# Expert layer of a decoder: the answers' store behind the loads of the next expert but one, and high and low parts of the down weights in one product

## The chip, the cores and the metric

The kernel runs on one core of one Trainium2 chip. The metric is device time in microseconds (us), from the start to the end of one execution; lower is better. Before the change the median of three runs is 3141.9 us (3138.22 to 3142.24).

## The reference

Two decoder layers on x of 32 x 256 tokens with 256 features. Each layer adds self-attention, cross-attention to a context and a feed-forward part, each on a layer-normed x. The change touches only the feed-forward part of layer 0, a mixture of 16 experts of which each token uses one, with room for 512 tokens in each:

```python
score = softmax(xf @ Wg + bg); gate = max(score); idx = argmax(score)
buf[idx, pos] = xf                                  # 16 experts x 512 tokens x 256
h = relu(einsum('ecd,edh->ech', buf, W1) + b1)      # 256 -> 1024
y = einsum('ech,ehd->ecd', h, W2) + b2              # 1024 -> 256
out = y[idx, pos] * gate
```

All inputs and outputs are float32.

## The kernel before

The kernel is written for the five engines by hand. Each engine has its own program, in a fixed order, and the programs meet at semaphores. The phases follow one another: attention of layer 0 and the routing, the experts (phase c), then the parts of layer 1. An engine executes strictly in the order written, so a wait holds back all that is written behind it. That holds for SyncE too, whose program is a list of DMA issues with waits between them.

In phase c each expert's 1024 hidden features are eight blocks of 128 (MC = 8), so there are 128 blocks, n = 0 to 127, and n // 8 is the expert. TensorE does per block (`pe_phase_c`):

- up products (`pe_c_up`, L2041): 128 hidden features for 512 tokens, into bank 0 or 1. To keep float32 accuracy, weights and tokens are each split into a high part and a low part, the rest; three of the four products are made, each over two halves of the 256 features, so there are six products of 512 columns.
- in the fourth block of an expert, the transposes of the next expert's tokens (`pe_c_turn`, L1967), eight of 128 x 128, into banks 2 and 3;
- down products (`pe_c_down`, L2078 and L2081) of the block three earlier (LAG = 3): for each of four groups of 128 tokens the high hidden part times the high and the low part of the down weights, then the low hidden part times the high part. These are twelve products of 256 columns. They add up in banks 4 to 7 over the eight blocks of an expert.

ScalarE copies the high parts of the weights (L2006 up, L2020 down) and of the tokens (L1976) and makes the hidden block twice (L2050, L2057). GpSimd subtracts to get the low parts of the weights (L2012, L2026). VectorE makes the low parts of the hidden block (L2064) and of the tokens (L1983) and, once an expert's last down block is through, adds the bias b2 to each of the four banks and writes the answers `ex_y` (`dve_c_out`, L2091). Between these it prepares the weights of the last feed-forward part in small steps (L1743 to L1768), one or two per block. The first down block of an expert waits for the banks until the answers of the expert before are out:

```python
    c.bank_out[4 + q] = (s.y, QC * e + q + 1)
```

SyncE (`sp_phase_c`) issues for each expert the load of its tokens (L1947), up weights (L1908) with bias (L1909), down weights (L1915) with bias (L1916), and the store of its answers (L2099; the last expert's in two halves, L2102 and L2104). The load of the tokens waits until the tile's old contents are transposed; the load of the down weights waits for the answers of the expert two before, since the bias tile is shared. All four weight loads of an expert raise one semaphore, and ScalarE's first copy of a weight piece waits for all four.

```python
    for e in range(E):
        if e + 1 < E:
            sp_c_load(c, d, queue[e + 1], e + 1)
```

Of the kernel before, what the change touches and what calls it, by code (L numbers as in the profile page):

```python
# [7 lines left out]
F32 = mybir.dt.float32  # L8
F32R = mybir.dt.float32r
# [3 lines left out]
ALU = mybir.AluOpType  # L13
ACT = mybir.ActivationFunctionType
AX = mybir.AxisListType

P = 128
B = 32
S = 256
D = 256  # L20
# [5 lines left out]
E = 16  # L26
# [1861 lines left out]
QC, MC = CAP // P, FH // P  # L1888
# [32 lines left out]
LAG = 3  # L1921


def setup_c(c):
    r = c.ex = Box()
    r.x, r.y = c.sb("ex_x", [P, QC, D]), c.sb("ex_y", [P, QC, D])
    r.w1, r.w2 = ([t[:, :].rearrange("p (k n) -> p k n", k=n) for t in ring] for ring, n in ((c.w1, KC), (c.w2, MC)))
    r.b1, r.b2 = c.b1, c.b2
    r.x_high, r.x_low = c.ring("ex_xh", 2, [P, KC, CAP], F32R), c.ring("ex_xl", 2, [P, KC, CAP], F32R)
    r.w1_high, r.w1_low = c.ring("ex_w1h", 2, [P, KC, 2 * P], F32R), c.ring("ex_w1l", 2, [P, KC, 2 * P], F32R)  # L1930
    r.w2_high, r.w2_low = c.ring("ex_w2h", 2, [P, 2, D], F32R), c.ring("ex_w2l", 2, [P, 2, D], F32R)
    r.hid = c.ring("ex_h", 2, [P, CAP])
    r.high, r.low = c.ring("ex_hh", LAG + 1, [P, CAP], F32R), c.ring("ex_hl", LAG + 1, [P, CAP], F32R)
    s = r.s = Box()
    s.x_in, s.w_in = c.sem("ex_x_in", 16 * E), c.w_in
    s.turned, s.x_high, s.x_low = c.sem("ex_xT", 2 * E), c.sem("ex_xh", 2 * E), c.sem("ex_xl", 2 * E)
    s.w1_high, s.w1_low = c.sem("ex_w1_high", PIECES), c.sem("ex_w1_low", PIECES)
    s.w2_high, s.w2_low = c.sem("ex_w2_high", PIECES), c.sem("ex_w2_low", PIECES)
    s.up, s.high, s.hid, s.low = (c.sem("ex_" + n, BLOCKS) for n in ("up", "high", "hid", "low"))
    s.down, s.y, s.y_out = c.sem("ex_down", BLOCKS), c.sem("ex_y", 4 * E), c.sem("ex_y_out", 16 * E)  # L1940
    s.y_last = c.sem("ex_y_last", 16)


def sp_c_x(c, queue, e):
# [17 lines left out]
def pe_c_turn(c, e, k):  # L1962
    s, r, bank = c.ex.s, c.ex, 2 + k
    c.pe.wait_ge(s.x_in, 16 * (e + 1))
    c.pe.wait_ge(*c.bank_out[bank])
    for q in range(QC):
        m = c.nc.tensor.transpose(c.banks[bank][:, q * P:(q + 1) * P], r.x[:, q, k * P:(k + 1) * P], c.consts.ident[:, :])  # L1967
    m.then_inc(s.turned, 1)
    c.bank_out[bank] = (s.x_low, 2 * e + k + 1)


def act_c_x_high(c, e, k):
    s = c.ex.s
    c.act.wait_ge(s.turned, 2 * e + k + 1)
    c.act.wait_ge(s.up, MC * (e - 1))
    c.nc.scalar.activation(c.ex.x_high[e % 2][:, k, :], c.banks[2 + k][:, :], ACT.Copy).then_inc(s.x_high, 1)  # L1976
# [15 lines left out]
def down_piece(r, j):  # L1992
    e, at = j // (MC // 2) % 2, j % (MC // 2)
    return r.w2[e][:, 2 * at:2 * (at + 1), :]


def loaded(j):
    e = j // (MC // 2)
    return e % 2, 64 * (e // 2 + 1)
# [16 lines left out]
def act_c_down_high(c, j):  # L2016
    s, r, (par, count) = c.ex.s, c.ex, loaded(j)
    c.act.wait_ge(s.w_in[par], count)
    c.act.wait_ge(s.down, 2 * (j - 1))
    c.nc.scalar.activation(r.w2_high[j % 2][:, :, :], down_piece(r, j), ACT.Copy).then_inc(s.w2_high, 1)  # L2020


def pool_c_down_low(c, j):
    s, r = c.ex.s, c.ex
    c.pool.wait_ge(s.w2_high, j + 1)
    c.nc.gpsimd.tensor_tensor(r.w2_low[j % 2][:, :, :], down_piece(r, j), r.w2_high[j % 2].bitcast(F32)[:, :, :],  # L2026
                              ALU.subtract).then_inc(s.w2_low, 1)


def pe_c_up(c, n):  # L2030

    s, r, bank = c.ex.s, c.ex, n % 2
    e, m1 = divmod(n, MC)
    c.pe.wait_ge(s.x_low, 2 * e + 2)
    c.pe.wait_ge(s.w1_low, n // 2 + 1)
    c.pe.wait_ge(*c.bank_out[bank])
    w, x = (r.w1_high[n // 2 % 2], r.w1_low[n // 2 % 2]), (r.x_high[e % 2], r.x_low[e % 2])
    cols = slice(m1 % 2 * P, (m1 % 2 + 1) * P)
    for i, (a, b) in enumerate(((0, 0), (0, 1), (1, 0))):
        for k in range(KC):  # L2040
            m = c.nc.tensor.matmul(c.banks[bank][:, :], w[a][:, k, cols], x[b][:, k, :], start=(i + k == 0), stop=(i + k == 3))  # L2041
    m.then_inc(s.up, 1)
    c.bank_out[bank] = (s.hid, n + 1)
# [23 lines left out]
def pe_c_down(c, n):  # L2067

    s, r, at = c.ex.s, c.ex, n % (LAG + 1)
    e, m1 = divmod(n, MC)  # L2070
    w = r.w2_high[n // 2 % 2][:, m1 % 2, :], r.w2_low[n // 2 % 2][:, m1 % 2, :]
    c.pe.wait_ge(s.high, n + 1)
    c.pe.wait_ge(s.w2_low, n // 2 + 1)
    for q in range(QC):
        if m1 == 0:
            c.pe.wait_ge(*c.bank_out[4 + q])
        for b in range(2):
            c.nc.tensor.matmul(c.banks[4 + q][:, 0:D], r.high[at][:, q * P:(q + 1) * P], w[b], start=(m1 + b == 0), stop=False)  # L2078
    c.pe.wait_ge(s.low, n + 1)
    for q in range(QC):  # L2080
        m = c.nc.tensor.matmul(c.banks[4 + q][:, 0:D], r.low[at][:, q * P:(q + 1) * P], w[0], start=False, stop=(m1 == MC - 1))  # L2081
    m.then_inc(s.down, 1)
    for q in range(QC):
        c.bank_out[4 + q] = (s.y, QC * e + q + 1)


def dve_c_out(c, e, q):
    s, r = c.ex.s, c.ex
    c.dve.wait_ge(s.down, MC * (e + 1))
    c.dve.wait_ge(s.y_out, 16 * e)  # L2090
    c.nc.vector.tensor_tensor(r.y[:, q, :], c.banks[4 + q][:, 0:D], r.b2[e % 2][:, :], ALU.add).then_inc(s.y, 1)  # L2091


def sp_c_out(c, answer, e):

    s, y = c.ex.s, c.ex.y
    if e < E - 1:
        c.sp.wait_ge(s.y, QC * (e + 1))
        c.nc.sync.dma_start(answer, y[:, :, :]).then_inc(s.y_out, 16)  # L2099
    else:  # L2100
        c.sp.wait_ge(s.y, QC * e + 2)
        c.nc.sync.dma_start(answer[:, 0:2, :], y[:, 0:2, :]).then_inc(s.y_out, 16)  # L2102
        c.sp.wait_ge(s.y, QC * (e + 1))
        c.nc.sync.dma_start(answer[:, 2:4, :], y[:, 2:4, :]).then_inc(s.y_last, 16)  # L2104


def pe_phase_c(c):
    for k in range(KC):
        pe_c_turn(c, 0, k)
    for n in range(BLOCKS + LAG):  # L2110
        if n < BLOCKS:
            pe_c_up(c, n)
        if n % MC == 3 and n // MC + 1 < E:
            for k in range(KC):
                pe_c_turn(c, n // MC + 1, k)
        if n == 4 * MC + 5:
            pe_positions(c)
        if n >= LAG:
            pe_c_down(c, n - LAG)
    for n in range(TURNS):  # L2120
        pe_weights(c, n)


def act_phase_c(c):
    for k in range(KC):
        act_c_x_high(c, 0, k)
    act_c_up_high(c, 0)
    for n in range(BLOCKS):
        if n % 2 == 0 and n // 2 + 1 < PIECES:
            act_c_up_high(c, n // 2 + 1)  # L2130
        if n % 2 == 1:
            act_c_down_high(c, n // 2)
        act_c_high(c, n)
        act_c_hidden(c, n)
        if n % MC == 4 and n // MC + 1 < E:
            for k in range(KC):
                act_c_x_high(c, n // MC + 1, k)
        if n == 4 * MC + 6:
            act_positions(c)
    for n in range(TURNS):  # L2140
        act_weights(c, n)


def dve_phase_c(c):
    for k in range(KC):
        dve_c_x_low(c, 0, k)
    steps = 10 * SLICES
    for n in range(BLOCKS + LAG):
        if n < BLOCKS:
            dve_c_low(c, n)  # L2150
        if n % MC == 4 and n // MC + 1 < E:
            for k in range(KC):
                dve_c_x_low(c, n // MC + 1, k)
        if n >= MC + LAG - 1 and (n - LAG + 1) % MC == 0:
            for q in range(QC):
                dve_c_out(c, (n - LAG + 1) // MC - 1, q)
        for step in range(steps * (n - MC) // (BLOCKS - 2 * MC), steps * (n + 1 - MC) // (BLOCKS - 2 * MC)):
            if 0 <= step < steps:
                dve_weights(c, step)
# [11 lines left out]
def sp_phase_c(c, d):  # L2171
    queue, answer = (d[n].rearrange("(e c p) d -> e p c d", e=E, p=P) for n in ("queue", "expert_out"))
    sp_c_load(c, d, queue[0], 0)
# [3 lines that stand above are left out]
        if e == 0:  # L2177
            sp_positions(c, d)
            sp_weights(c, d)
        if e == E - 2:  # L2180
            sp_d_first(c, d)
        sp_c_out(c, answer[e], e)
    c.sp.wait_ge(c.ex.s.y_out, 16 * E)
    c.sp.wait_ge(c.ex.s.y_last, 16)

# [906 lines left out]
```

## Time and profile before

| | |
|---|---|
| median of 3 runs | 3141.9 us |
| profiled execution, its own time | 3153.42 us |
| span of its trace | 3151.7 us |
| mean granted clock of TensorE | 0.966 |
| busy share: TensorE, VectorE, ScalarE, GpSimd | 92%, 76%, 63%, 48% |
| the expert phase on TensorE, first up to last down product | 1317.3 to 1817.8 us |

All times in the views are us from the start of the span. A busy share is an average over stages with different limits; for this change only the expert phase counts, about a sixth of the span. PE is TensorE's matmul, PEld its weight load, DVE is VectorE, ACT ScalarE, POOL GpSimd, SP SyncE, and SPq its queue of DMA issues. The granted clock is 1.00 at 2.4 GHz and 0.50 at 1.2 GHz.

### The profile page before, as it was taken

The page shows a single profiled execution, that of the slowest core. Times are in us where ns is not written, and L with a number is a line of the kernel's source. Part 1 is how long each engine was busy: PE and PEld are TensorE (multiplying, and loading weights), DVE is VectorE, ACT ScalarE, POOL GpSimd, SP SyncE. Part 2 cuts the span into 40 slices and gives each one's busy share as a digit, 9 for nine tenths or more (in the row PEclk, how much of TensorE's full clock was granted, in tenths as well). Part 3 has the DMA queues.
Part 4 walks back from the last instruction along what each step waited for, and adds up shares of the span by engine and source line. Part 5 has one row for each costly group of instructions (what it writes and reads, how often), then busy time and mean ns, then how long its engine had stood idle before and what let it go on. Part 6 is the DMA issues. An engine that isn't in the chain of part 4 may idle for free. (4 is left out here: it accounts for less than half of the span.)

```text
span 3151.7 us, 58593 instructions
## 1 busy us (share of the span) xinstructions
PE 2900.5 (92%) x21366; PEld 2133.3 (68%) x21366; DVE 2400.4 (76%) x5069; ACT 1980.9 (63%) x3574; POOL 1499.4 (48%) x2051
## 2 busy tenths in 40 slices
PE   6899999999999999778878889799999999999998
PEld 3666666666666667667767766577777777777766
DVE  4788888888888876354545478479899899898886
ACT  5788888888888874344545534356556556556553
POOL 4477777777777763332323364123333333333332
PEclk8999999999999999898888989899999999999999
DMA  8987777888877774623232354653553554454330
GB/s 156 159 115 125 111 107 113 116 115 115 122 113 107 107 104 106 202 97 112 84 126 84 118 156 141 151 124 72 82 89 69 82 89 69 82 89 67 60 52 18
DMA packets 303535, 331.00 MB, mean 105 GB/s; under 512 B 36534, under 2 KB 280102, under 8 KB 303248
## 3 DMA queue, kind: packets, MB, share of 16 engines
q1 hardware_dynamic: 288848, 303.19, 52.4%
q0 software_dynamic: 6144, 15.68, 2.1%
q10 hardware_dynamic: 8256, 8.39, 0.8%
q8 instruction: 170, 2.79, 0.4%
q14 instruction: 117, 0.96, 0.1%
HBM read 110.60 MB, written 65.08 MB: 56 GB/s over the span
## 5 line engine op out<-in xcount | busy, mean ns | idle before, releaser
L655 DVE TENSOR_REDUCE xa_mx<-bank 128x2 f32<-128x512 f32 x1024 | 663.6, 685 | 157.7 <-PE bank L645 151.0
L734 ACT ACTIVATE xa_p<-bank 128x512 f32<-128x512 f32 x1024 | 567.8, 600 | 280.4 <-PE bank L724 260.2
L2064 DVE TENSOR_TENSOR ex_hl<-ex_h,ex_hh 128x512 fp32r<-128x512 f32 x128 | 91.1, 711 | 251.1 <-ACT ex_h L2057 250.7
L1085 ACT ACTIVATE xa_p<-bank 128x384 f32<-128x384 f32 x512 | 231.1, 495 | 67.0 <-PE bank L1073 63.6
L753 PE MATMUL bank<-xa_p,xa_v 128*32 128x256 f32 x4096 | 268.5, 385 | 5.0 <-DVE xa_p L743 4.1
L1094 POOL TENSOR_SCALAR_AFFINE_SELECT xa_p<-xa_p 128x256 f32<-128x256 f32 x512 | 204.5, 424 | 82.8 <-ACT xa_p L1085 82.6
L2050 ACT ACTIVATE ex_hh<-bank,ex_b 128x512 fp32r<-128x512 f32 x128 | 88.1, 688 | 241.9 <-PE bank L2041 241.0
L645 PE MATMUL bank<-xa_ks,xa_qs 96*128 96x256 bf16 x1024 | 189.8, 277 | 32.7 <-DMA xa_qs<-xa_pq 17.8
L2026 POOL TENSOR_TENSOR ex_w2l<-ex_w,ex_w2h 128x512 fp32r<-128x512 f32 x64 | 83.4, 1303 | 264.6 <-ACT ex_w2h L2020 264.6
L743 DVE TENSOR_SCALAR xa_p<-xa_p 128x1024 f32<-128x1024 f32 x256 | 185.1, 744 | 26.5 <-ACT xa_p L734 26.5
L1766 POOL TENSOR_TENSOR fp_v<-fp_v,fp_p 128x1408 f32<-128x1408 f32 x31 | 98.6, 3179 | 210.3 <-DVE fp_v L1757 210.3
L724 PE MATMUL bank<-ex_w,xa_ks 99*128 99x256 bf16 x1024 | 186.6, 274 | 6.5 <-ACT xa_p L734 1.3
L724 PE MATMUL bank<-xa_qs,xa_ks 99*128 99x256 bf16 x1024 | 173.2, 274 | 19.9 <-DMA xa_qs<-xa_row 13.6
L753 PEld LDWEIGHTS bank<-xa_p,xa_v 128*32 128x32 f32 x4096 | 111.7, 109 | 104.8 <-issue 35.4
L645 PE MATMUL bank<-xa_ks,ex_w 96*128 96x256 bf16 x1024 | 176.2, 273 | 4.2 <-DVE xa_mx L655 2.6
L2672 PE MATMUL bank<-ff_wg,fe_xnt 128*128 128x352 f32 x512 | 173.9, 463 | 0.7 <-ACT fe_xnt L2665 0.7
L2672 PE MATMUL bank<-ff_wu,fe_xnt 128*128 128x352 f32 x512 | 172.2, 463 | 0.6 <-ACT fe_g L2690 0.6
L615 PE MATMUL bank<-ff_wd,fe_ht 128*128 128x256 f32 x744 | 165.6, 379 | 0.0
L1073 PE MATMUL bank<-ex_w 96*128 96x256 f16 (+1 forms) x1024 | 154.3, 250 | 5.9 <-ACT xa_p L1085 5.2
L615 PEld LDWEIGHTS bank<-ff_wd,fe_ht 128*128 128x128 f32 x744 | 141.3, 190 | 24.2
L1036 POOL TENSOR_TENSOR ra_parts<-ra_sine,ra_parts 128x512 f16<-128x512 f32 x128 | 145.3, 1155 | 15.9 <-ACT ra_parts L1028 15.9
L645 PEld LDWEIGHTS bank<-xa_ks,xa_qs 96*128 96x128 bf16 x1024 | 78.7, 98 | 104.9 <-DVE xa_mx L655 62.5
(320 smaller groups left out, 7661.2 us busy)
## 6 DMA issues: line engine op xcount, KB each, us to landing
ex_w<-ra_parts SPq DMA_DIRECT2D x384, 128.0 KB, 4.6
xa_ks<-xa_pk SPq DMA_DIRECT2D x384, 128.0 KB, 4.8
ex_w<-in_L_ffn_W SPq DMA_DIRECT2D x32, 1024.0 KB, 7.0
xa_qs<-xa_pq SPq DMA_DIRECT2D x192, 128.0 KB, 6.7
ex_w<-xa_pq SPq DMA_DIRECT2D x192, 128.0 KB, 4.3
ra_x<-in_x SPq DMA_DIRECT2D x32, 256.0 KB, 9.7
xa_ctx<-in_ctx_t SPq DMA_DIRECT2D x64, 128.0 KB
queue<-zeros ACTq DMA_DIRECT2D x4, 2048.0 KB, 11.3
```

Of the source, the lines that this page charges most:

```text
L615: m = c.nc.tensor.matmul(ps[:, tc * D:(tc + 1) * D], left[:, k, tc * P:(tc + 1) * P], right[:, k, :], start=(k == 0), stop=(k == chunks - 1))
L645: m = c.nc.tensor.matmul(ps[:, tc * S:(tc + 1) * S], c.xa.q_stack[par][0:STACK3, h, tc * P:(tc + 1) * P], c.xa.k_stack[par][0:STACK3, h, : ...
L655: c.nc.vector.tensor_reduce(c.xa.row_max[:, :, n], halves(c.banks[2 + n % 2]), AX.X, ALU.max).then_inc(s.max_taken, 1)
L724: m = c.nc.tensor.matmul(ps[:, kc * S:(kc + 1) * S], c.xa.k_stack[par][:, h, kc * P:(kc + 1) * P], c.xa.q_stack[par][:, h, :], start=True, ...
L734: c.nc.scalar.activation(c.xa.p_beside[:, n // 2 % 4, :, n % 2, :], halves(c.banks[n % 2]), ACT.Exp, scale=SCALE).then_inc(s.exp, 1)
L743: c.nc.vector.tensor_scalar(p, p, 1.0, math.exp(-DEPTH), ALU.min, ALU.max).then_inc(s.clipped, 1)
L753: m = c.nc.tensor.matmul(bank[WIDE * quad:WIDE * quad + WIDE, at + q0:at + S], v[:, kc, 4 * g + quad, :], p(4 * g + quad, kc), start=(kc = ...
L1036: c.nc.gpsimd.tensor_tensor(r.parts[:, kind, 1, which], r.sine[:, kind, which], r.parts[:, kind, 0, which], ALU.subtract).then_inc(s.low, 1)
L1073: m = c.nc.tensor.matmul(ps[:, kc * S:kc * S + S - kc * P], r.k_stack[par][:, h, kc * P:(kc + 1) * P], r.q_stack[par][:, h, kc * P:S], sta ...
L1085: c.nc.scalar.activation(c.xa.p_after[:, n // 2 % 4, n % 2, 0:S + P], c.banks[n % 2][:, 0:S + P], ACT.Exp, scale=1.0 / math.sqrt(2.0 * DH) ...
L1094: c.nc.gpsimd.affine_select(out=diagonal, in_=diagonal, compare_op=ALU.is_ge, fill=0.0, base=0, pattern=[[0, TC], [1, P]], channel_multipl ...
L2672: m = c.nc.tensor.matmul(c.banks[bank][:, 0:HALF], c.ff.xn_t[:, k, tc * P:(tc + 1) * P], w[:, k, cols], start=(k == 0), stop=(k == KC - 1))
```

## The change

Three things change, all in phase c.

1. SyncE: in the loop over the experts the store of expert e-1 stands where that of e stood, behind the loads of e+1. The store of the last expert follows after the loop.
2. The high and low parts of the down weights lie side by side in one tile `ex_w2s`. In the down block one product of 512 columns takes the place of two of 256: the high hidden part times both parts, into all 512 columns of the bank. The product of the low hidden part stays at 256 columns and goes into the left half. The answer is then the sum of the left half, the right half and the bias. VectorE makes it in two steps, left half plus bias (L2091) and right half added to that (`dve_c_out_low`, L2097); a bank is free after the second. The steps of the four banks are interleaved.
3. The transposes of the next tokens stand in the fifth block of an expert instead of the fourth, with what ScalarE and VectorE do to their results one block later too, and so does a small piece of layer 1 (`pe_positions`).

```diff
-    r.w2_high, r.w2_low = c.ring("ex_w2h", 2, [P, 2, D], F32R), c.ring("ex_w2l", 2, [P, 2, D], F32R)
+    r.w2_both = c.ring("ex_w2s", 2, [P, 2, 2, D], F32R)
...
-        for b in range(2):
-            c.nc.tensor.matmul(c.banks[4 + q][:, 0:D], r.high[at][:, q * P:(q + 1) * P], w[b], start=(m1 + b == 0), stop=False)
+        c.nc.tensor.matmul(c.banks[4 + q][:, :], r.high[at][:, q * P:(q + 1) * P], w[:, m1 % 2, :, :].rearrange("p a n -> p (a n)"),
+                           start=(m1 == 0), stop=False)
...
-    c.nc.vector.tensor_tensor(r.y[:, q, :], c.banks[4 + q][:, 0:D], r.b2[e % 2][:, :], ALU.add).then_inc(s.y, 1)
+    c.nc.vector.tensor_tensor(r.y[:, q, :], c.banks[4 + q][:, 0:D], r.b2[e % 2][:, :], ALU.add).then_inc(s.y_part, 1)
+
+
+def dve_c_out_low(c, e, q):
+    s, r = c.ex.s, c.ex
+    c.dve.wait_ge(s.y_part, QC * e + q + 1)
+    c.nc.vector.tensor_tensor(r.y[:, q, :], c.banks[4 + q][:, D:2 * D], r.y[:, q, :], ALU.add).then_inc(s.y, 1)
...
-        if n % MC == 3 and n // MC + 1 < E:
+        if n % MC == 4 and n // MC + 1 < E:
             for k in range(KC):
                 pe_c_turn(c, n // MC + 1, k)
...
             for q in range(QC):
                 dve_c_out(c, (n - LAG + 1) // MC - 1, q)
+                if q:
+                    dve_c_out_low(c, (n - LAG + 1) // MC - 1, q - 1)
+            dve_c_out_low(c, (n - LAG + 1) // MC - 1, QC - 1)
...
-        sp_c_out(c, answer[e], e)
+        if e:
+            sp_c_out(c, answer[e - 1], e - 1)
+    sp_c_out(c, answer[E - 1], E - 1)
```

The order on TensorE at a change of expert, from the last down block of expert 0 to the first down block of expert 1 and the up products after it. Before, with `ex_x` the next tokens, `ex_hh` and `ex_hl` the hidden parts:

```order
L2081 MATMUL bank<-ex_w2h,ex_hl 128x256 x4
L2041 MATMUL bank<-ex_xh,ex_w1h 128x512 x2
L2041 MATMUL bank<-ex_xl,ex_w1h 128x512 x2
L2041 MATMUL bank<-ex_xh,ex_w1l 128x512 x2
L1967 MATMUL bank<-ident,ex_x 128x128 x8
L2078 MATMUL bank<-ex_w2h,ex_hh 128x256
L2078 MATMUL bank<-ex_w2l,ex_hh 128x256
```

With the change:

```order
L2077 MATMUL bank<-ex_w2s,ex_hh 128x512 x4
L2081 MATMUL bank<-ex_w2s,ex_hl 128x256 x4
L2041 MATMUL bank<-ex_xh,ex_w1h 128x512 x2
L2041 MATMUL bank<-ex_xl,ex_w1h 128x512 x2
L2041 MATMUL bank<-ex_xh,ex_w1l 128x512 x2
L1967 MATMUL bank<-ident,ex_x 128x128 x8
L2077 MATMUL bank<-ex_w2s,ex_hh 128x512 x4
L2081 MATMUL bank<-ex_w2s,ex_hl 128x256 x4
```

The first down block of the new expert, the first two rows there, now stands ahead of the transposes. On VectorE the same change of expert:

```order
 L2064 TENSOR_TENSOR ex_hl<-ex_h,ex_hh 128x512
-L2091 TENSOR_TENSOR ex_y<-bank,ex_b 128x256 x4
+L2091 TENSOR_TENSOR ex_y<-bank,ex_b 128x256 x2
+L2097 TENSOR_TENSOR ex_y<-bank,ex_y 128x256
+L2091 TENSOR_TENSOR ex_y<-bank,ex_b 128x256
+L2097 TENSOR_TENSOR ex_y<-bank,ex_y 128x256
+L2091 TENSOR_TENSOR ex_y<-bank,ex_b 128x256
+L2097 TENSOR_TENSOR ex_y<-bank,ex_y 128x256 x2
 L1747 RECIPROCAL fp_i<-fp_s 128x16
```

Four operations become eight, and each bank is read twice. On SyncE, from the last weight load of layer 1 on, before:

```order
L1833 DMA wx_Wv<-in_L_xattn_Wv 64x256
L2099 DMA expert_out<-ex_y 128x4x256
L1947 DMA ex_x<-queue 128x4x256
L1908 DMA ex_w<-in_L_ffn_W 128x2x1024
L1909 DMA ex_b<-in_L_ffn_b 128x8
L1915 DMA ex_w<-in_L_ffn_W 128x8x256
L1916 DMA ex_b<-in_L_ffn_b 128x256
L2099 DMA expert_out<-ex_y 128x4x256
```

With the change:

```order
L1833 DMA wx_Wv<-in_L_xattn_Wv 64x256
L1947 DMA ex_x<-queue 128x4x256
L1908 DMA ex_w<-in_L_ffn_W 128x2x1024
L1909 DMA ex_b<-in_L_ffn_b 128x8
L1915 DMA ex_w<-in_L_ffn_W 128x8x256
L1916 DMA ex_b<-in_L_ffn_b 128x256
L2105 DMA expert_out<-ex_y 128x4x256
L1947 DMA ex_x<-queue 128x4x256
```

The first store moves behind the five loads of expert 2.

## Rows read from the trace of the kernel before


**Rows 1.** waits of the expert stretch, 1317 to 1820: us in total, times, longest

```profile
PE bank L1967 <- DMA ex_x<-queue: 90.0, 14, 7.3
```

**Rows 2.** SyncE's own waits in the same stretch, same columns

```profile
SPq L2099 <- DVE ex_y L2091: 391.5, 15, 29.2
```

**Rows 3.** timeline of all engines, 1347 to 1362: start us, us, engine, line

```profile
1347.66 0.63 PE L2041 MATMUL bank<-ex_xh,ex_w1h 128*128 128x512 f32 x2
...
1348.34 1.41 DVE L2091 TENSOR_TENSOR ex_y<-bank,ex_b 128x256 f32<-128x256 f32 x4
...
1349.78 0.38 SPq L2099 DMA_DIRECT2D expert_out<-ex_y  x1
...
1350.20 0.51 SPq L1947 DMA_DIRECT2D ex_x<-queue  x1
...
1352.45 0.63 SPq L1915 DMA_DIRECT2D ex_w<-in_L_ffn_W  x1
1353.12 2.34 SPq L1916 DMA_DIRECT2D ex_b<-in_L_ffn_b  x1
...
1355.97 1.97 PE L1967 MATMUL bank<-ident,ex_x 128*128 128x128 f32 x8 [6.75 <-DMA ex_x<-queue]
...
1360.30 0.64 PE L2041 MATMUL bank<-ex_xh,ex_w1h 128*128 128x512 f32 x2
```

**Rows 4.** window: length, busy us (instructions) of PE, PEld, DVE, ACT, POOL, granted clock, DMA share, GB/s

```profile
1354.00:1355.00 1.00, 0.00 (x0) 0.00 (x0) 0.00 (x0) 0.00 (x0) 0.00 (x0) 0.50 0.98 332
```

**Rows 5.** timeline of TensorE, 1322 to 1329

```profile
1325.62 1.03 PE L1967 MATMUL bank<-ident,ex_x 128*128 128x128 f32 x8
...
1327.92 0.63 PE L2041 MATMUL bank<-ex_xh,ex_w1h 128*128 128x512 f32 x2
```

**Rows 6.** timeline of TensorE, 1772 to 1782

```profile
1774.68 1.97 PE L1967 MATMUL bank<-ident,ex_x 128*128 128x128 f32 x8 [6.61 <-DMA ex_x<-queue]
...
1779.02 1.05 PE L2041 MATMUL bank<-ex_xh,ex_w1h 128*128 128x512 f32 x2
```

**Rows 7.** timeline of TensorE, 1784 to 1822

```profile
1785.16 0.63 PE L2041 MATMUL bank<-ex_xh,ex_w1h 128*128 128x512 f32 x2
...
1786.55 0.28 PE L2078 MATMUL bank<-ex_w2h,ex_hh 128*128 128x256 f32 x1
...
1787.98 0.63 PE L2041 MATMUL bank<-ex_xh,ex_w1h 128*128 128x512 f32 x2
...
1800.64 0.28 PE L2078 MATMUL bank<-ex_w2h,ex_hh 128*128 128x256 f32 x1
...
1801.41 0.38 PE L2078 MATMUL bank<-ex_w2h,ex_hh 128*128 128x256 f32 x1
...
1802.22 0.63 PE L2041 MATMUL bank<-ex_xh,ex_w1h 128*128 128x512 f32 x2
```

**Rows 8.** timeline of VectorE, 1796 to 1806

```profile
1799.93 1.41 DVE L2091 TENSOR_TENSOR ex_y<-bank,ex_b 128x256 f32<-128x256 f32 x4
```

**Rows 9.** groups by line, expert stretch: busy us, mean ns, idle before

```profile
L2012 POOL TENSOR_TENSOR ex_w1l<-ex_w,ex_w1h 128x512 fp32r<-128x512 f32 x64 | 84.0, 1314 | 82.4 <-ACT ex_w1h L2006 82.4
...
L2006 ACT ACTIVATE ex_w1h<-ex_w 128x512 fp32r<-128x512 f32 x62 | 39.1, 630 | 0.0
...
L2091 DVE TENSOR_TENSOR ex_y<-bank,ex_b 128x256 f32<-128x256 f32 x64 | 22.6, 418 | 3.8 <-PE bank L2081 3.8
```

**Rows 10.** DMA issues, 1348 to 1380: KB each, median us to landing

```profile
ex_x<-queue SPq DMA_DIRECT2D x1, 512.0 KB, 5.7
ex_b<-in_L_ffn_b SPq DMA_DIRECT2D x1, 128.0 KB, 8.7
```

**Rows 11.** windows of 2 us in a later stage, columns as in rows 4

```profile
1994.00:1996.00 2.00, 0.85 (x4) 0.40 (x3) 0.00 (x0) 1.09 (x2) 0.00 (x0) 1.00 1.13 123
...
2000.00:2002.00 2.00, 1.39 (x9) 0.70 (x9) 2.00 (x5) 0.54 (x2) 0.00 (x0) 1.00 0.41 157
2002.00:2004.00 2.00, 2.00 (x6) 1.56 (x5) 1.97 (x6) 0.63 (x1) 0.03 (x1) 0.50 0.74 232
```

More of the change, by code:

```diff
@@ L1940, in setup_c @@
     s.down, s.y, s.y_out = c.sem("ex_down", BLOCKS), c.sem("ex_y", 4 * E), c.sem("ex_y_out", 16 * E)
-    s.y_last = c.sem("ex_y_last", 16)
+    s.y_last, s.y_part = c.sem("ex_y_last", 16), c.sem("ex_y_part", 4 * E)
 def sp_c_x(c, queue, e):
@@ L2019, in act_c_down_high @@
     c.act.wait_ge(s.down, 2 * (j - 1))
-    c.nc.scalar.activation(r.w2_high[j % 2][:, :, :], down_piece(r, j), ACT.Copy).then_inc(s.w2_high, 1)
+    c.nc.scalar.activation(r.w2_both[j % 2][:, :, 0, :], down_piece(r, j), ACT.Copy).then_inc(s.w2_high, 1)
 def pool_c_down_low(c, j):
@@ L2025, in pool_c_down_low @@
     c.pool.wait_ge(s.w2_high, j + 1)
-    c.nc.gpsimd.tensor_tensor(r.w2_low[j % 2][:, :, :], down_piece(r, j), r.w2_high[j % 2].bitcast(F32)[:, :, :],
+    c.nc.gpsimd.tensor_tensor(r.w2_both[j % 2][:, :, 1, :], down_piece(r, j), r.w2_both[j % 2].bitcast(F32)[:, :, 0, :],
                               ALU.subtract).then_inc(s.w2_low, 1)
@@ L2070, in pe_c_down @@
     e, m1 = divmod(n, MC)
-    w = r.w2_high[n // 2 % 2][:, m1 % 2, :], r.w2_low[n // 2 % 2][:, m1 % 2, :]
+    w = r.w2_both[n // 2 % 2]
     c.pe.wait_ge(s.high, n + 1)
@@ L2076, in pe_c_down @@
             c.pe.wait_ge(*c.bank_out[4 + q])
-        for b in range(2):
-            c.nc.tensor.matmul(c.banks[4 + q][:, 0:D], r.high[at][:, q * P:(q + 1) * P], w[b], start=(m1 + b == 0), stop=False)
+        c.nc.tensor.matmul(c.banks[4 + q][:, :], r.high[at][:, q * P:(q + 1) * P], w[:, m1 % 2, :, :].rearrange("p a n -> p (a n)"),
+                           start=(m1 == 0), stop=False)
     c.pe.wait_ge(s.low, n + 1)
     for q in range(QC):
-        m = c.nc.tensor.matmul(c.banks[4 + q][:, 0:D], r.low[at][:, q * P:(q + 1) * P], w[0], start=False, stop=(m1 == MC - 1))
+        m = c.nc.tensor.matmul(c.banks[4 + q][:, 0:D], r.low[at][:, q * P:(q + 1) * P], w[:, m1 % 2, 0, :], start=False, stop=(m1 == MC - 1))
     m.then_inc(s.down, 1)
@@ L2112, in pe_phase_c @@
             pe_c_up(c, n)
-        if n % MC == 3 and n // MC + 1 < E:
+        if n % MC == 4 and n // MC + 1 < E:
             for k in range(KC):
                 pe_c_turn(c, n // MC + 1, k)
-        if n == 4 * MC + 5:
+        if n == 4 * MC + 6:
             pe_positions(c)
@@ L2134, in act_phase_c @@
         act_c_hidden(c, n)
-        if n % MC == 4 and n // MC + 1 < E:
+        if n % MC == 5 and n // MC + 1 < E:
             for k in range(KC):
                 act_c_x_high(c, n // MC + 1, k)
-        if n == 4 * MC + 6:
+        if n == 4 * MC + 7:
             act_positions(c)
@@ L2150, in dve_phase_c @@
             dve_c_low(c, n)
-        if n % MC == 4 and n // MC + 1 < E:
+        if n % MC == 5 and n // MC + 1 < E:
             for k in range(KC):
```

## The prediction

> **What bounds the kernel now.** I read the waits of the expert stretch first, then the timeline of one change of expert, then the clock, then a block without any wait. TensorE is the engine to look at: in the whole stretch it has only one wait that costs anything, and that one is new in every expert from the third on. Fourteen times it stands before the transposes of the next expert's tokens (L1967) until their load has landed, 90.0 us in all [rows 1]. The load is late because SyncE holds it back: its queue spends 391.5 us at the wait of the store (L2099) for the answers [rows 2], and the loads of the next expert but one stand behind that store. Rows 3 show it at the first change. I call t = 0 the moment when the last down product of the old expert is through and the next up product starts (1347.66). VectorE adds the answers from 0.68 to 2.09, the store is issued at 2.12, the tokens at 2.54, the down weights at 4.79, their bias at 5.46. The transposes wait for the tokens until 8.31, and the next up products start only at 12.64.
>
> The wait costs more than itself. While TensorE stands, the granted clock falls to 0.50, that is 1.2 GHz [rows 4], and the transposes and the down block after it run at that level. From the transposes to the next up product the first change takes 4.33 us [rows 3], the last 4.34 [rows 6]; the fourteen lie between 3.7 and 4.3, mean 4.16. The one change whose tokens were there in time takes 2.30 at 2.4 GHz [rows 5]. So 14 x 1.86 = 26.0 us go to the low clock, and 2.4 more because in five of them the next two up products still take 1.05 instead of 0.63 [rows 6, 5].
>
> **What a block costs.** Without waits six up products of 512 columns take 1.39 us, 0.232 each, and twelve down products of 256 columns 1.43, 0.119 each [rows 7]. The weight loads beside them are hidden in both.
>
> **The change, part by part.**
>
> *Store behind the loads.* The tokens of expert e+1 now stand behind the store of e-2, not of e-1, so SyncE can issue them as soon as those of e are transposed. That is t = 6.6 of one change; with the 5.7 us that such a load took to land [rows 10] they are there at 12.3, and they are needed a whole expert later, near t = 30. The wait goes in full: **-90.0**, and with it the low clock: **-28.4**.
>
> *One product of 512 columns.* Per block eight products of 256 (0.954) become four of 512. I price these by the up products, which have the same type, width and a new weight load each: 0.927. That is -0.027 a block, times 128: **-3.4**. The bounds are 0 and about -6 (no gain, and twice as much if a fixed cost per product is larger than the rows show). The Trainium skill (TensorE: Matmul & The Clock Gate, section Back-to-back issue gap) puts the spacing of isolated matmuls at the columns over 2.4 GHz plus 2.5 ns. By that rule, an estimate, a merged pair saves 2.5 ns and the term would be -1.3; the spacings here are wider than its figures, so I stay with the rows.
>
> *Answers in two steps.* VectorE now does eight operations where it did four. The four take 1.41 us with 0.418 each [rows 8, 9], so they start every 0.33. I take the same for L2097, which reads one bank and one tile as L2091 does. The order is b0 b1 a0 b2 a1 b3 a2 a3, so a bank is free after the third, fifth, seventh and eighth: 1.08, 1.74, 2.40 and 2.73 after the start.
>
> This matters because of the third part: the transposes move from the fourth block of an expert to the fifth. Until now they stood between the end of the old expert and the first down product of the new one, which writes the same four banks. Now the first down block comes straight after the up products. The trace has this case once, at the last expert, which has no next tokens to turn: the additions start at 1799.93 [rows 8], the down products at 1800.64, 0.71 later; the fourth addition ends at 1801.34 and the first product into its bank, at 1801.41, is drawn out to 0.38, which puts the hand-over at about 0.17; the block takes 1.58 instead of 1.43 [rows 7]. With eight operations the banks are handed over 1.25, 1.91, 2.57 and 2.90 after the start. The products stand at each one; the last runs from 2.90, and the four products of the low part follow: 2.90 + 0.23 + 0.48 = 3.61. Without waits it would be 0.71 + 0.93 + 0.48 = 2.12. So each change of expert gets a **new wait of 1.49 us**; fifteen of them, less the 0.15 that was there: **+22.2**. The bounds: 1.2 if the hand-over is hidden, 2.4 if each of the eight must end before the next starts (8 x 0.46), so 18 to 36.
>
> *What stays covered.* The additions hold VectorE until t = 3.4; what queues behind them are the weight-preparation steps and the low part of the hidden block, which TensorE asks for three blocks later. The high and low parts of the tokens are made one block later and still three blocks ahead of use. At the end of the phase four more additions lie ahead of the last store: 4 x 0.33, **+1.3**.
>
> *What is late next.* The down weights of the next expert still wait for the answers, in both kernels. They are now issued at t = 3.44 and their bias at 4.1; with the 8.7 us that this bias took in a crowd of 3 MB [rows 10] all is there by 12.8. TensorE's blocks then end at 4.29, 7.96 (with 0.87 for the transposes), 10.76, 13.56 and 16.36, where the next expert's first up product needs its weights split: 0.63 on ScalarE and 1.31 on GpSimd [rows 9]. So they must land by 14.4. That leaves 1.6 us even at the slow landing, and with only a store behind them they should come sooner. The store itself has until t = 25, when the next answers are written; even in expert 14, where the twelve loads of the next layer are issued ahead of it, that is enough.
>
> **Sum.** -90.0 - 28.4 - 3.4 + 22.2 + 1.3 = -98.3. The profiled execution took 3153.4 and would take 3055.1. The median of the runs is 3141.9, 11.5 below it, so I forecast 3043.6. As a check: an expert would take 8 x 2.80 + 0.87 + 1.49 = 24.8 us. Now the transposes follow one another every 32.2 us, from 1355.97 to 1774.68 in thirteen steps [rows 3, 6]; 8 x 2.82, the transposes, the wait and the low clock explain 31.9 of it, and the other 0.3, some 4 us in all, I leave where it is.
>
> **Rivals.**
>
> *The new waits take the clock down.* TensorE would stand four times within some 3 us, 15 times. If each change left it at 1.2 GHz for as long as the old wait did, that costs 15 x 1.9 = 28 more: 3072. For it: in a later stage, after stretches with TensorE busy 0.85 and 1.39 of 2 us, the clock went to 0.50 although no single wait was long [rows 11]. Against it: in those stretches themselves it stayed at 1.00, and here the 20 us around the waits are dense. The Trainium skill speaks for this rival (the same page, section A second HAM failure mode: psum-queue depth-cycling): short idles between groups of matmuls, as a kernel goes round its PSUM banks, can make the clock swing between its levels. Rows 11 show both outcomes. Chance 0.11; it may also strike only some of the fifteen.
>
> *The weights come late.* The down weights are behind the doubled answers; should the last landing take 12 us instead of 8.7, they come at 16.1, 1.7 too late, fourteen times: +24, 3068. Against it is the shorter crowd. Chance 0.07.
>
> *Slower.* The wide product takes its right side from a tile that two engines write, and fills a whole bank. If it streamed at half the speed, 0.46 instead of 0.232, the 512 of them would cost 117 more: 3161. It decides from 0.424 a product. The up products have the same form at 0.232, which is nearly all the evidence needed: 0.02.
>
> *It doesn't do what it says.* If the tokens still waited for the answers, for instance because the semaphore that guards their tile is raised late, 90 and 28 would stay, the transposes would again cover the additions, and 3.4 less 1.3 would be left: 3140. The issue order speaks against it: 0.01. Something between, with half of the gain eaten by a wait I don't see: 0.04.
>
> **How the numbers follow.** Forecast 0.75, with its own range of 3030 to 3056 from the bounds above. The range goes from 3028 (new waits at 1.2 us, merged products at -6, and the 4 us by which the runs before differ) to 3072, where the clock rival ends. A measurement of this kernel tells about 0.2%, 6 us, from no change. Faster 0.97, the same 0.01, slower 0.02.
>
> **What would show it.** Right: no wait of L1967 for the tokens; the clock at 1.00 through the experts; the wide products spaced 0.23; a wait of the down products for L2097 of about 1.5 us per change, 22 us in all; a change of expert every 24.8 us; the stretch some 98 us shorter and all else the same. Wrong: TensorE or ScalarE waiting for weights, low clock after the changes, or more than 30 us of waits for the additions.

## The result

The change takes 3040.6 us where the kernel before takes 3142.1 (medians of four runs each): a ratio of 0.968, 95% interval 0.966 to 0.970, or 101.4 us less. The forecast was 3043.6. In a second set of runs the ratio was 0.968 again (0.966 to 0.969, 102.4 us less).

The page of the profiled execution after the change, its span and the busy time of the engines:

```profile
span 3036.9 us, 57647 instructions
...
PE 2867.1 (94%) x20854; PEld 2075.6 (68%) x20854; DVE 2402.9 (79%) x5133; ACT 1982.4 (65%) x3574; POOL 1500.8 (49%) x2051
```

The two spans differ by 114.8, more than the medians. To see what belongs to the change I take the first and the last block of the experts. One row of the view of the up products gives both, as "first and last start"; before and after:

```profile
L2041 PE MATMUL bank<-ex_xh,ex_w1h x256: 389/397/763, 1317.3 to 1810.9; 128*128 128x512 f32 x128
```

```profile
L2041 PE MATMUL bank<-ex_xh,ex_w1h x256: 390/397/767, 1306.4 to 1694.9; 128*128 128x512 f32 x128
```

| stretch, us | before | after | difference |
|---|---|---|---|
| start to the first up product | 1317.3 | 1306.4 | -10.9 |
| first to last up block | 493.6 | 388.5 | -105.1 |
| last up block to the end | 1340.8 | 1342.0 | +1.2 |

The first line is not the change's: nothing ahead of the experts was touched, and in the other traces below the first up product starts anywhere between 1309 and 1314. So about ten of the 114.8 us come from ahead of the experts; the profiled execution of before took 11 us more than its median. The second line is the change, and the third is the longer end of the phase, forecast at +1.3.

In the waits of the expert stretch the transposes no longer appear; [rows 1] had 90.0 us there. What TensorE now waits for are the answers (us in total, times, longest):

```profile
PEld bank L2077 <- DVE ex_y L2097: 13.3, 30, 0.5
...
PE bank L2077 <- DVE ex_y L2097: 8.5, 30, 0.4
```

One change of expert after the change answers to [rows 3] (start us, us, engine, line):

```profile
1335.55 0.63 PE L2041 MATMUL bank<-ex_xh,ex_w1h 128*128 128x512 f32 x2
...
1336.28 0.75 DVE L2091 TENSOR_TENSOR ex_y<-bank,ex_b 128x256 f32<-128x256 f32 x2
...
1336.95 0.41 DVE L2097 TENSOR_TENSOR ex_y<-bank,ex_y 128x256 f32<-128x256 f32 x1
...
1337.51 1.08 PE L2077 MATMUL bank<-ex_w2s,ex_hh 128*128 128x512 f32 x2 [0.40 <-DVE ex_y L2097]
...
1338.27 0.75 DVE L2097 TENSOR_TENSOR ex_y<-bank,ex_y 128x256 f32<-128x256 f32 x2
...
1338.74 0.83 PE L2077 MATMUL bank<-ex_w2s,ex_hh 128*128 128x512 f32 x2 [0.16 <-DVE ex_y L2097]
...
1339.09 0.37 SPq L1915 DMA_DIRECT2D ex_w<-in_L_ffn_W  x1
...
1339.50 0.58 SPq L1916 DMA_DIRECT2D ex_b<-in_L_ffn_b  x1
...
1339.88 0.63 PE L2041 MATMUL bank<-ex_xh,ex_w1h 128*128 128x512 f32 x2
...
1340.12 0.43 SPq L2105 DMA_DIRECT2D expert_out<-ex_y  x1
...
1341.26 1.03 PE L1967 MATMUL bank<-ident,ex_x 128*128 128x128 f32 x8
...
1342.32 0.37 SPq L1947 DMA_DIRECT2D ex_x<-queue  x1
```

The new expert's first up product starts at 1335.55. The additions start 0.73 later, and the four wide products of the down block start one by one as the banks are handed over, at 1.95, 2.53, 3.19 and 3.53 of the change (the rows draw two of them together). The next up product starts at 1339.88, so the whole block, up and down products, takes 4.33. A block without waits takes 2.77, from one first up product to the next, as the next rows of TensorE show, where four wide products need 0.90 and four narrow ones 0.48:

```profile
1318.95 0.63 PE L2041 MATMUL bank<-ex_xh,ex_w1h 128*128 128x512 f32 x2
...
1320.34 1.07 PE L2077 MATMUL bank<-ex_w2s,ex_hh 128*128 128x512 f32 x4
1321.24 0.64 PE L2081 MATMUL bank<-ex_w2s,ex_hl 128*128 128x256 f32 x4
1321.72 0.63 PE L2041 MATMUL bank<-ex_xh,ex_w1h 128*128 128x512 f32 x2
```

So the new wait is 4.33 - 2.77 = 1.56 a change. The row of waits shows only 0.57 of it (8.5 us in 15 changes), because it counts from the modelled end of a product, later than the moment at which the next could start; the spacing of the starts is what counts. The transposes (1341.26) follow without a wait: their tokens were issued in the change before, as those for the next one are at 1342.32.

The clock stays up at all fifteen changes of expert. Windows of the expert stretch from ahead of the first change to behind the last, with the granted clock third from the right:

```profile
1320.00:1500.00 180.00, 175.19 (x880) 143.45 (x879) 114.58 (x207) 115.27 (x192) 76.70 (x59) 1.00 0.44 140
1500.00:1690.00 190.00, 184.67 (x925) 151.08 (x924) 130.39 (x224) 121.02 (x200) 83.50 (x62) 1.00 0.42 133
```

And the weights come in time. The down weights and their bias are issued at 1339.09 and 1339.50, 3.54 and 3.95 after the start of the change (3.44 and 4.1 were forecast). The bias lands 6.3 us later, at 10.3 of the change, and ScalarE has no wait for it:

```profile
ex_b<-in_L_ffn_b SPq DMA_DIRECT2D x1, 128.0 KB, 6.3
```

### The profile page after: what moved, and what is told of

It reads as the page before. It is cut to its first block and busy times, and to the rows that moved or that the text cites. A ratio compares the mean times of both kernels' runs of the same rounds, so it can differ in the third digit from the quotient of the medians.

```text
span 3036.9 us, 57647 instructions
## 1 busy us (share of the span) xinstructions
PE 2867.1 (94%) x20854; PEld 2075.6 (68%) x20854; DVE 2402.9 (79%) x5133; ACT 1982.4 (65%) x3574; POOL 1500.8 (49%) x2051
## 5 line engine op out<-in xcount | busy, mean ns | idle before, releaser
L2064 DVE TENSOR_TENSOR ex_hl<-ex_h,ex_hh 128x512 fp32r<-128x512 f32 x128 | 94.6, 739 | 140.9 <-ACT ex_h L2057 140.8
L724 PE MATMUL bank<-xa_qs,xa_ks 99*128 99x256 bf16 x1024 | 173.3, 274 | 19.4 <-DMA xa_qs<-xa_row 12.8
L2077 PE MATMUL bank<-ex_w2s,ex_hh 128*128 128x512 f32 x512 | 149.6, 405 | 10.0 <-DVE ex_y L2097 8.5
L2026 POOL TENSOR_TENSOR ex_w2s<-ex_w,ex_w2s 128x512 fp32r<-128x512 f32 x64 | 85.1, 1329 | 132.7 <-ACT ex_w2s L2020 132.7
```

The costliest lines, as they stand in the source:

```text
L724: m = c.nc.tensor.matmul(ps[:, kc * S:(kc + 1) * S], c.xa.k_stack[par][:, h, kc * P:(kc + 1) * P], c.xa.q_stack[par][:, h, :], start=True, ...
L2077: c.nc.tensor.matmul(c.banks[4 + q][:, :], r.high[at][:, q * P:(q + 1) * P], w[:, m1 % 2, :, :].rearrange("p a n -> p (a n)"), start=(m1 = ...
```

## The experiments

All are compared with the kernel before, run beside them on the same chip. Its median was 3148.0 in the first set and 3145.2 in the second.

**Store alone.** The kernel before, with only SyncE's order changed.

```diff
-        sp_c_out(c, answer[e], e)
+        if e:
+            sp_c_out(c, answer[e - 1], e - 1)
+    sp_c_out(c, answer[E - 1], E - 1)
```

> The kernel before with the store moved, and nothing else. Theory S (the terms of the sum stand by themselves): the wait for the tokens goes in all fourteen experts, 90.0 us by the profile plus 14 x 0.17 because the profile counts it from the modelled end of the last product, and the low clock with it, 28.4: 3142.1 - 120.8 = 3021. There is no wait for the answers, since the four additions hand the banks over by 2.26 after the last down block and the transposes stand in front of the down products until then. So it would be faster than the full change by some 19 us. Rival T (the later place of the transposes is what lets the tokens come in time): a wait of some us per expert before the transposes is left and the time is 3060 or more.

Measured: 3027.0, ratio 0.961 (0.960 to 0.963), 121.1 us less than before (120.8 forecast). TensorE at one change of expert:

```profile
1342.38 0.63 PE L2041 MATMUL bank<-ex_xh,ex_w1h 128*128 128x512 f32 x2
...
1343.77 1.03 PE L1967 MATMUL bank<-ident,ex_x 128*128 128x128 f32 x8
...
1346.07 0.63 PE L2041 MATMUL bank<-ex_xh,ex_w1h 128*128 128x512 f32 x2
```

The block with the transposes takes 3.69, a plain one of 2.82 and 0.87 for the transposes: no wait at all, neither for the tokens nor for the answers. Theory S holds and rival T falls. The store's new place alone carries the gain and more; what the rest of the change adds costs 19 us.

**Merge alone.** The wide product and the answers in two steps, on the old order of SyncE and with the transposes in the fourth block.

```diff
-        if e:
-            sp_c_out(c, answer[e - 1], e - 1)
-    sp_c_out(c, answer[E - 1], E - 1)
+        sp_c_out(c, answer[e], e)
...
-        if n % MC == 4 and n // MC + 1 < E:
+        if n % MC == 3 and n // MC + 1 < E:
             for k in range(KC):
                 pe_c_turn(c, n // MC + 1, k)
```

> The wide product and the answers in two steps, with the store and the transposes where they were before. Theory S: the merged products give 128 x 0.053 = 6.8; but the store waits for four more additions, 4 x 0.33 = 1.32, and the tokens behind it come that much later, fourteen times: +18.5, and +1.3 at the end: 3142.1 - 6.8 + 19.8 = 3155, slower than before, with the wait before the transposes at some 108 us instead of 90. Rival W (the wide product by itself is worth a good part of the gain): 3136 or less.

Measured: 3161.7, ratio 1.004 (1.002 to 1.006), 13.7 us slower than before, 13 forecast. The wait for the tokens (the first of the fifteen, 13.7, is the start of the phase and stood there before too):

```profile
PE bank L1967 <- DMA ex_x<-queue: 121.5, 15, 13.7
```

That is 107.8 in fourteen changes against 90.0, or 1.27 each: nearly the four additions of 0.33. Rival W falls. The low clock follows as before, here 4.30 from the transposes to the up products:

```profile
1351.29 1.97 PE L1967 MATMUL bank<-ident,ex_x 128*128 128x128 f32 x8 [7.45 <-DMA ex_x<-queue]
...
1355.59 0.62 PE L2041 MATMUL bank<-ex_xh,ex_w1h 128*128 128x512 f32 x2
```

So work that shortens every block made the kernel slower, since the same edit lengthened the chain that the loads hung on.

**Transposes back.** The full change with the transposes in the fourth block, and what ScalarE and VectorE do with them one block earlier again.

```diff
-        if n % MC == 4 and n // MC + 1 < E:
+        if n % MC == 3 and n // MC + 1 < E:
             for k in range(KC):
                 pe_c_turn(c, n // MC + 1, k)
```

> The full change with the transposes back in the fourth block of an expert. Theory S: the 0.87 us of the transposes stand between the up products and the first down products again, and cover part of the hand-over: of the new wait of 1.56 some 0.65 is left at fourteen changes, all of it at the last one: 3040.6 - 14 x 0.91 = 3028. Rival T: the tokens are late again at that place, and a wait for them returns: 3045 or more. Rival H (the down products wait for something else than the additions, for instance because the bank is written in full): the new wait stays 1.56 and the time 3041.

Measured: 3033.8, ratio 0.963 (0.962 to 0.964), 114.3 us less than before, which is some 12 better than the full change; 13 was forecast. TensorE:

```profile
1343.59 0.63 PE L2041 MATMUL bank<-ex_xh,ex_w1h 128*128 128x512 f32 x2
...
1344.98 1.04 PE L1967 MATMUL bank<-ident,ex_x 128*128 128x128 f32 x8
...
1346.77 0.83 PE L2077 MATMUL bank<-ex_w2s,ex_hh 128*128 128x512 f32 x2 [0.17 <-DVE ex_y L2097]
...
1347.91 0.62 PE L2041 MATMUL bank<-ex_xh,ex_w1h 128*128 128x512 f32 x2
```

The block takes 4.32; a plain one with the transposes would take 3.65, so 0.67 of wait is left (0.65 forecast). Rivals T and H fall. A new wait shows: ScalarE, at its first copy of the next expert's weights, now comes a little too early for them, 0.46 each, which reaches TensorE nowhere:

```profile
ACT ex_w1h L2006 <- DMA ex_b<-in_L_ffn_b: 6.5, 14, 0.7
```

**Answers first.** The same, and VectorE adds the answers ahead of the low part of the hidden block.

```diff
     for n in range(BLOCKS + LAG):
-        if n < BLOCKS:
-            dve_c_low(c, n)
...
         if n >= MC + LAG - 1 and (n - LAG + 1) % MC == 0:
             for q in range(QC):
...
             dve_c_out_low(c, (n - LAG + 1) // MC - 1, QC - 1)
+        if n < BLOCKS:
+            dve_c_low(c, n)
```

> As the one with the transposes back, and on VectorE the additions of the answers ahead of the low part of the hidden block instead of behind it. Theory S: they start at 0.19 after the last down block instead of 0.68, so the banks are handed over at 1.44, 2.10, 2.76 and 3.09, and the products, which come at 2.26 at the earliest, lose 0.13 per change (1.07 at the last): 3040.6 - 14 x 1.43 - 0.5 = 3020. The low part of the hidden block comes 2.9 us later, with three blocks until it is asked for. Rival D (VectorE's order has no slack there): ScalarE or TensorE waits for the low part, and the time is above that of the kernel with the transposes back alone.

Measured: 3021.9, ratio 0.960 (0.958 to 0.961), 126.1 us less than before (122 forecast), the fastest of all. TensorE, and VectorE beside it:

```profile
1339.77 0.63 PE L2041 MATMUL bank<-ex_xh,ex_w1h 128*128 128x512 f32 x2
...
1341.16 1.04 PE L1967 MATMUL bank<-ident,ex_x 128*128 128x128 f32 x8
...
1343.58 0.63 PE L2041 MATMUL bank<-ex_xh,ex_w1h 128*128 128x512 f32 x2
```

```profile
1339.97 0.76 DVE L2091 TENSOR_TENSOR ex_y<-bank,ex_b 128x256 f32<-128x256 f32 x2 [0.97 <-PE bank L2081]
...
1341.97 0.74 DVE L2097 TENSOR_TENSOR ex_y<-bank,ex_y 128x256 f32<-128x256 f32 x2
1342.63 0.68 DVE L2064 TENSOR_TENSOR ex_hl<-ex_h,ex_hh 128x512 fp32r<-128x512 f32 x1
```

The additions start 0.20 after the change instead of 0.73; the block takes 3.81, 0.16 more than it must. The low part of the hidden block (L2064) follows at 2.86, and nobody waits for it: rival D falls. Its median is 5.1 us below that of the store alone, less than the 6 us that a measurement tells from none, though all five runs of the one (3018.4 to 3022.7) lie below the five of the other (3022.8 to 3027.5). Not all of the 5.1 belongs to the edit. The first and last starts of the up products, here and in the store alone:

```profile
L2041 PE MATMUL bank<-ex_xh,ex_w1h x256: 387/397/764, 1310.5 to 1679.1; 128*128 128x512 f32 x128
```

```profile
L2041 PE MATMUL bank<-ex_xh,ex_w1h x256: 389/397/764, 1312.9 to 1684.7; 128*128 128x512 f32 x128
```

The stretch between them is 3.2 shorter (368.6 against 371.8), and the end of the phase, with four more additions ahead of the last store, is 1.1 longer (from the last up block to the end of the span 1341.6 against 1340.5). So of the 4.5 us by which the two spans differ (3020.7 and 3025.2) some 2 belong to the edit; 2.4 stand ahead of the experts, where both kernels are the same.

**One step.** The full change, and the second step left out.

```diff
-    c.nc.vector.tensor_tensor(r.y[:, q, :], c.banks[4 + q][:, 0:D], r.b2[e % 2][:, :], ALU.add).then_inc(s.y_part, 1)
+    c.nc.vector.tensor_tensor(r.y[:, q, :], c.banks[4 + q][:, 0:D], r.b2[e % 2][:, :], ALU.add).then_inc(s.y, 1)
...
-                if q:
-                    dve_c_out_low(c, (n - LAG + 1) // MC - 1, q - 1)
-            dve_c_out_low(c, (n - LAG + 1) // MC - 1, QC - 1)
```

> The full change without the second step of the answers (the right half of the banks, the share of the low part of the down weights, is left out of the result). The wide products stay as they are. Theory S: four additions hand the banks over as at the last expert of the kernel before, 0.15 us per change instead of 1.56: 15 x 1.41 and 1.3 at the end, 22.5 us less than the full change. Rival H (the wait comes from the wide product or the full bank, not from the number of additions): the wait stays near 1.56 and the time within 4 us of the full change.

Measured: 3023.1, ratio 0.962 (0.960 to 0.963), 19.7 us less than the full change beside it (3042.8), 22.5 forecast. TensorE at a change of expert:

```profile
1339.56 0.63 PE L2041 MATMUL bank<-ex_xh,ex_w1h 128*128 128x512 f32 x2
...
1342.56 0.63 PE L2041 MATMUL bank<-ex_xh,ex_w1h 128*128 128x512 f32 x2
```

The block takes 3.00, so 0.23 of wait is left where 0.15 was expected. The additions start 0.05 later after the change here than at the last expert before (0.73 and 0.67), and wide products without a wait would reach the last bank 0.03 earlier than narrow ones did (2.07 and 2.10). The wait comes from the number of additions, not from the wide product; rival H falls.

**Longer wait.** The full change with eight more operations in the answers.

```diff
-                dve_c_out(c, (n - LAG + 1) // MC - 1, q)
+                for again in (1, 0, 2):
+                    dve_c_out(c, (n - LAG + 1) // MC - 1, q, again)
...
+    m = c.nc.vector.tensor_tensor(r.z[:, :] if again else r.y[:, q, :], c.banks[4 + q][:, 0:D], r.b2[e % 2][:, :], ALU.add)
```

> The full change with each of the first steps done three times, twice into a spare tile, so sixteen operations stand where eight stood. Theory S with the clock staying up: the last bank is handed over 2.77 us later, fifteen times, and 2.6 more at the end: 44 us more than the full change, and a granted clock of 1.00 through the experts. Rival C (waits of this kind take the clock down, and 1.56 us is only just too short): 28 us more on top of that, 72, and a granted clock of 0.50 in the blocks after the changes of expert.

Measured: 3118.3, ratio 0.992 (0.990 to 0.993), 75.5 more than the full change, where theory S had 44 and rival C 72. Rival C is right. TensorE, and windows of 1 us:

```profile
1343.34 0.63 PE L2043 MATMUL bank<-ex_xh,ex_w1h 128*128 128x512 f32 x2
...
1346.74 0.47 PE L2079 MATMUL bank<-ex_w2s,ex_hh 128*128 128x512 f32 x1 [1.85 <-DVE ex_y L2102]
1347.98 0.51 PE L2079 MATMUL bank<-ex_w2s,ex_hh 128*128 128x512 f32 x1 [0.76 <-DVE ex_y L2102]
1349.30 1.22 PE L2079 MATMUL bank<-ex_w2s,ex_hh 128*128 128x512 f32 x2 [0.82 <-DVE ex_y L2102]
...
1351.17 1.05 PE L2043 MATMUL bank<-ex_xh,ex_w1h 128*128 128x512 f32 x2
```

```profile
1347.00:1348.00 1.00, 0.24 (x2) 0.02 (x1) 1.00 (x4) 0.00 (x0) 1.00 (x1) 1.00 0.00 0
1348.00:1349.00 1.00, 0.48 (x1) 0.16 (x1) 1.00 (x4) 0.00 (x0) 0.06 (x1) 0.88 0.00 0
1349.00:1350.00 1.00, 0.70 (x2) 0.66 (x3) 0.97 (x5) 0.00 (x0) 0.00 (x0) 0.50 0.00 0
```

TensorE stands 1.85, 0.76 and 0.82 us with single products between, the granted clock falls to 0.50, and the end of the block and the next up products run at 1.2 GHz (1.05 instead of 0.63). The block lasts 7.83 instead of 4.33. The stretch from first to last up block is 460.8 against 389.5 in the full change beside it, 71.3 longer. The last bank is handed over 2.77 later, as expected (the last addition ends at 6.24 of the change instead of 3.47), and TensorE waits for nothing else that the full change does not wait for. So 15 x 2.77 of the 71.3 are the longer wait and the other 29.8 the clock, 2.0 a change.

**The change once more**, with nothing edited, beside the two kernels above on one chip.

> The change itself once more, beside the two that are compared with it: about 101 us less than the kernel before, a ratio near 0.968.

Measured: 3042.8, ratio 0.968 (0.966 to 0.969); first to last up block 389.5. So the two sets can be compared within about 1 us of that stretch.

## Why the prediction was right, and where it missed

**The wait for the tokens and the low clock** (-90.0 and -28.4) went in full, and the store's place alone did it (store alone). One thing was short here: the profile's 90.0 count from the modelled end of the last product. From the start at which the transposes could have begun, 1347.66 + 1.39, to 1355.97 [rows 3] are 6.92 us, not 6.75. That is 0.17 in each of fourteen: -2.4 that the sum lacked. It was visible in the rows. With it the two terms come to 120.8, and the store alone gave 121.1. A small part is short as well: the five slow blocks behind a change of expert took 3.32 to 3.61 instead of 2.82, 2.9 together where the sum had 2.4.

**The wide product** is the term that was mis-sized: -3.4 was forecast, the block fell from 2.82 to 2.77, 0.053 x 128 = -6.8. It lies outside the lower bound of -6 too. The step that failed was to price the wide down products by the up products, 0.232 each; they take 0.227. Why the up products are wider apart is open: five of their six spacings in the trace are 0.229 to 0.236, so it is not one slow start at the change from another kind of product. By the rule for isolated products in the Trainium skill (TensorE: Matmul & The Clock Gate, section Back-to-back issue gap) the term would have been -1.3, an estimate. The trace does not agree with that rule for these products, each of which brings its own weight load: neither in the spacing of 256 columns (0.119 us, 0.109 by the rule) nor in what a merged pair saves (0.013, 0.0025).

**The answers in two steps**: 1.56 a change, 1.49 forecast, so +23.3 after the 0.15 that was there, +22.2 forecast. One step and transposes back show that the number of additions and the place of the transposes make it. The eight operations did start every 0.33. Of the 0.07 that the wait was longer, 0.05 is their start, 0.73 after the change where the rows of before have 0.68 [rows 3].

**The end of the phase**: +1.2, +1.3 forecast.

**Covered things** stayed covered: the weights landed at 10.3 of a change, where 14.4 was the limit and 12.8 the forecast.

The terms as measured are -92.4 - 28.4 - 6.8 + 23.3 + 1.2 = -103.1. The two traces give -103.9 from the first up product on. The 0.8 between the two is the second block of the phase, which took 1.77 instead of 2.56, ahead of any change of expert; in the change once more it took 2.56 again. The medians give -101.4. So the forecast of -98.3 was 4.8 short by its terms: the two gains that were too small outweigh the wait that was too small. That the medians came within 3 us of it is in part luck.

The range does not follow from the bounds that the prediction names. With 18 to 36 for the waits and -6 to 0 for the products they give 3037 to 3061 where it says 3030 to 3056, and some 3033 with the 4 us between runs where it says 3028. The measured 3040.6 lies inside either way.

**The rivals.** Late weights and slow wide products were not seen, and no wait of L1967 for the tokens was left. The clock rival did not come with the change; with 4.33 us of waits (1.56 + 2.77) it came, at nearly the price worked out for it (2.0 a change, 1.9 forecast). The longer wait (0.50 in its windows) agrees with what the Trainium skill says for this rival (the same page, section A second HAM failure mode: psum-queue depth-cycling), that short idles between groups of matmuls can make the clock swing; the change itself, with 1.00 from 1320 to 1690, does not show it. Nothing between the two was run.

What the sum did not ask is which of the parts is worth having. The store gives 121 us. The wide product as it was put, with two steps behind it and the transposes out of the way, takes 19 of them back; with the transposes in their old place and the additions first it pays, by some 2 in the traces (5 between the medians).

## What to carry to other kernels

A load that stands behind a store in an in-order queue waits for the work that the store waits for; count the wait at the head of that queue before anything on the engine that starves. A merged product that leaves its sum in two halves of a bank moves work to whoever empties the bank, so price the hand-over of the banks at the place where the accumulation starts again, and keep work that needs none of those banks between the last product of the old group and the first of the new. When several edits come together, take the terms apart: here one part was slower alone and dearer than its gain in company.

## What was not expected of the hardware

- The idle time that a profile names before an instruction starts from the modelled end of the last one: 0.17 us too late for a product of 512 columns. Of fifteen waits of 1.56 us the row of waits shows 0.57 each. Spacings between starts gave the sum.
- Waits that are broken up by single products can take the clock down: 1.85, 0.76 and 0.82 us with one product between each did, waits of 1.56 in all did not.
- Eight VectorE operations of 128 x 256, four of them with a wait for an operation two or three places back on the same engine, started every 0.33 us, as four without such waits did.
